# A Mamba block's output product as three float32r products, with y split by ScalarE and GpSimd

### What does this kernel compute?

```python
def _mamba2(u, in_w, conv_w, conv_b, dt_bias, A_log, D, norm_w, out_w):
    zxbcdt = u @ in_w.T                                   # 256 -> 1160
    z, xBC, dt = ...
    xBC = silu(_dwconv_causal(xBC, conv_w, conv_b))       # 4 taps
    x, Bm, Cm = ...                                       # 8 heads of 64; 64; 64
    dt = softplus(dt + dt_bias)
    dA = exp(dt * -exp(A_log))
    h0 = zeros; _, ys = scan(step, h0, ...)               # over 64 steps
    y = ys + x * D
    y = y.reshape(b, L, 512) * silu(z)
    y = y * rsqrt(mean(y * y, axis=-1, keepdims=True) + 1e-05) * norm_w
    return y @ out_w.T                                    # 512 -> 256
...
h1 = _mamba2(x_h, *mh); h2 = flip(_mamba2(flip(x_h, axis=0), *mh), axis=0)
...                                                       # the same with mv on the columns
out = concatenate([v, h], axis=-1) @ fc_w.T + fc_b
```

### What was edited?

The folded weight is kept as a high and a low float32r part. ScalarE writes the high part of y by a copy to float32r, and GpSimd writes the low part as the difference. `project_hi` and `project_lo` take the place of `project`: high y with both parts of the weight, low y with the high part of the weight, each for half of the 512 channels. Each tile of 128 tokens adds up in a PSUM bank of its own. The four copies of `xtok` are split in two pairs around the first copy of y. The rows' sums of the other pass are loaded into the output tile itself and added in place.

```diff
--- before.py
+++ after.py
@@ -1138,6 +1138,7 @@
         PR_ = bank[0:3]
         G_ = bank[3]
         YA_, YB_ = bank[4:6], bank[6:8]
+        O_ = bank[4:8]
         PAIR = SEQS // 2
         NT = TOK // P
         GR = CT + 1
@@ -1150,12 +1151,11 @@
         neghalf = sb("neghalf", [P, TT])
         win_hi, win_lo = carried.win_hi, carried.win_lo
         raw, dtt, step_of_dt, dtb, nega = carried.raw, carried.dt, carried.step, carried.dtb, carried.nega
-        wf = [sb(f"wf{d}", [P, CT, E]) for d in range(2)]
+        wf = [{n: sb(f"wf{d}_{n}", [P, CT, E], F32R) for n in ("hi", "lo")} for d in range(2)]
         cw, cb = [[sb(f"{n}{d}", shape) for d in range(2)] for n, shape in (("cw", [P, GR, TAPS]), ("cb", [P, GR]))]
         dskip, normw = [[sb(f"{n}{d}", [P, CT]) for d in range(2)] for n in ("dskip", "normw")]
         bias = sb("bias", [P, E])
         xin = [sb(f"xin{u}", [P, TT, E]) for u in range(2)]
-        pv = [sb(f"pv{u}", [P, TT, E]) for u in range(2)]
         ot = [sb(f"ot{u}", [P, TT, E]) for u in range(2)]
         xT_hi, xT_lo = sb("xT_hi", [P, KT, CHUNK], F32R), sb("xT_lo", [P, KT, CHUNK], F32R)
         cv = sb("cv", [P, GR, CHUNK])
@@ -1166,6 +1166,7 @@
         dAb = sb("dAb", [P, PAIR, NH * L])
         inj = sb("inj", [P, PAIR, NH, L])
         S = sb("S", [P, PAIR, NH * L])
+        y_ = {n: sb(f"y_{n}", [P, CT, CHUNK], F32R) for n in ("hi", "lo")}
         y = sb("y", [P, CT, CHUNK])
         ssr = sb("ssr", [P, CHUNK])
         ms, rstd = sb("ms", [P, TT]), sb("rstd", [P, TT])
@@ -1194,6 +1195,7 @@
         xtok_done, xtok_copied, g_done = sem("xtok_done"), sem("xtok_copied"), sem("g_done")
         inj_ready, scanned, s_ready = sem("inj_ready"), sem("scanned"), sem("s_ready")
         y_done, y_read, gated, squared = sem("y_done"), sem("y_read"), sem("gated"), sem("squared")
+        wf_hi_ready, y_hi_ready, y_lo_ready = sem("wf_hi_ready"), sem("y_hi_ready"), sem("y_lo_ready")
         ss_done, ss_copied, col_done, col_read, rstd_ready = (sem("ss_done"), sem("ss_copied"), sem("col_done"),
                                                               sem("col_read"), sem("rstd_ready"))
         out_done, out_read = sem("out_done"), sem("out_read")
@@ -1248,8 +1250,8 @@
                     if c == NCHUNK:
                         for u in range(2):
                             sp.wait_ge(o_stored[u], NCHUNK // 2 * 16)
-                    sp.wait_ge(out_read, TT * (c - 1))
-                    move("p", c, pv[c % 2], False, pv_loaded[c % 2])
+                    sp.wait_ge(o_stored[c % 2], io_value(c - 2))
+                    move("p", c, ot[c % 2], False, pv_loaded[c % 2])
 
             def load_decay(c):
                 if c < ALL:
@@ -1335,10 +1337,18 @@
                 need(pool, out_read, TT * c)
                 pool.tensor_tensor(rstd[:, :], ms[:, :], neghalf[:, :], ALU.pow).then_inc(rstd_ready, 1)
 
+            def y_lo(c, half):
+                need(pool, out_done, TT * c)
+                pool.wait_ge(y_hi_ready, 2 * c + half + 1)
+                s = slice(2 * half, 2 * half + 2)
+                pool.tensor_tensor(y_["lo"][:, s, :], y[:, s, :], y_["hi"][:, s, :], ALU.subtract).then_inc(y_lo_ready, 1)
+
             inject(0)
             pool.wait_ge(scanned, PAIR)
             inject(1)
             for k in range(ALL):
+                y_lo(k, 0)
+                y_lo(k, 1)
                 root(k)
                 if k + 2 < ALL:
                     pool.wait_ge(scanned, PAIR * (k + 2))
@@ -1446,16 +1456,25 @@
                                                    start=True, stop=True)
                         mm.then_inc(y_done, 1)
 
-            def project(c, t):
-                for m in range(CT):
-                    if t == 0 and m == 0:
-                        pe.wait_ge(y_read, 4 * c + 2)
-                    if t == 0 and m % 2 == 0:
-                        pe.wait_ge(gated, 2 * c + m // 2 + 1)
-                    mm = pe.matmul(YA_[t // 2][:, (t % 2) * E:(t % 2 + 1) * E], y[:, m, t * P:(t + 1) * P],
-                                   wf[way(c)][:, m, :], start=(m == 0), stop=(m == CT - 1))
-                if t % 2:
-                    mm.then_inc(out_done, 1)
+            def project_hi(c, half):
+
+                pe.wait_ge(y_hi_ready, 2 * c + half + 1)
+                for t in range(TT):
+                    if half == 0 and t % 2 == 0:
+                        pe.wait_ge(y_read, 4 * c + t + 2)
+                    for m in (2 * half, 2 * half + 1):
+                        for wn in ("hi", "lo"):
+                            pe.matmul(O_[t][:, 0:E], y_["hi"][:, m, t * P:(t + 1) * P], wf[way(c)][wn][:, m, :],
+                                      start=(m == 0 and wn == "hi"), stop=False)
+
+            def project_lo(c, half):
+                pe.wait_ge(y_lo_ready, 2 * c + half + 1)
+                for t in range(TT):
+                    for m in (2 * half, 2 * half + 1):
+                        mm = pe.matmul(O_[t][:, 0:E], y_["lo"][:, m, t * P:(t + 1) * P], wf[way(c)]["hi"][:, m, :],
+                                       start=False, stop=(m == CT - 1))
+                    if half == 1:
+                        mm.then_inc(out_done, 1)
 
             def sum_squares(c):
                 pe.wait_ge(squared, 2 * c + 2)
@@ -1495,12 +1514,12 @@
                 if k == -1:
                     fold(1)
                 if k >= 0:
-                    project(k, 0)
-                    project(k, 1)
+                    project_hi(k, 0)
+                    project_lo(k, 0)
+                    project_hi(k, 1)
                     sum_squares(k)
-                    project(k, 2)
+                    project_lo(k, 1)
                     columns(k)
-                    project(k, 3)
 
         @block.scalar
         def _(act):
@@ -1535,11 +1554,17 @@
                 act.wait_ge(conv_done, GR * c + m + 2)
                 act.activation(xc[c % 2][:, m, :], cv[:, m, :], ACT.Silu, bias=cb[way(c)][:, m:m + 1]).then_inc(x_silued, 1)
 
-            def copy_xtok(c):
+            def copy_xtok(c, half):
                 need(act, y_done, 4 * c)
-                for p in range(PAIR):
+                for p in (2 * half, 2 * half + 1):
                     act.wait_ge(xtok_done, PAIR * c + p + 1)
                     act.activation(xtok[:, p, :], PR_[XTOK_BANK[p]][:, :], ACT.Copy).then_inc(xtok_copied, 1)
+
+            def y_hi(c, half):
+                need(act, out_done, TT * c)
+                act.wait_ge(gated, 2 * c + half + 1)
+                s = slice(2 * half, 2 * half + 2)
+                act.activation(y_["hi"][:, s, :], y[:, s, :], ACT.Copy).then_inc(y_hi_ready, 1)
 
             def square(c, half):
                 act.wait_ge(gated, 2 * c + half + 1)
@@ -1603,10 +1628,15 @@
                     for n, (_, _, _, first) in enumerate(PARTS):
                         if k == first + 6:
                             copy_dAT(n, PR_[2])
-                    copy_xtok(c)
+                    copy_xtok(c, 0)
+                if k >= 0:
+                    y_hi(k, 0)
+                if c < ALL:
+                    copy_xtok(c, 1)
                 if k + 2 < ALL:
                     copy_x1(k + 2)
                 if k >= 0:
+                    y_hi(k, 1)
                     square(k, 0)
                     square(k, 1)
                     copy_sums(k)
@@ -1628,8 +1658,13 @@
             def scale_by_norm(d):
                 dve.wait_ge(folded, d + 1)
                 for m in range(CT):
-                    dve.tensor_scalar(wf[d][:, m, :], (YA_, YB_)[d][m // 2][:, (m % 2) * E:(m % 2 + 1) * E],
-                                      normw[d][:, m:m + 1], None, ALU.mult).then_inc(wf_ready, 1)
+                    dve.tensor_scalar(wf[d]["hi"][:, m, :], (YA_, YB_)[d][m // 2][:, (m % 2) * E:(m % 2 + 1) * E],
+                                      normw[d][:, m:m + 1], None, ALU.mult).then_inc(wf_hi_ready, 1)
+                for m in range(CT):
+                    dve.wait_ge(wf_hi_ready, CT * d + m + 1)
+                    dve.scalar_tensor_tensor(out=wf[d]["lo"][:, m, :], in0=(YA_, YB_)[d][m // 2][:, (m % 2) * E:(m % 2 + 1) * E],
+                                             scalar=normw[d][:, m:m + 1], in1=wf[d]["hi"][:, m, :],
+                                             op0=ALU.mult, op1=ALU.subtract).then_inc(wf_ready, 1)
 
             def zero_first_part():
                 for q in range(2):
@@ -1712,7 +1747,7 @@
 
             def add_skip(c, half):
                 if half == 0:
-                    need(dve, out_done, 2 * c)
+                    need(dve, y_lo_ready, 2 * c)
                     need(dve, squared, 2 * c)
                 for q in range(2):
                     dve.wait_ge(y_done, 4 * c + 2 * half + q + 1)
@@ -1743,9 +1778,9 @@
                     dve.wait_ge(rstd_ready, c + 1)
                     if c >= 2:
                         dve.wait_ge(o_stored[c % 2], io_value(c - 2))
```

(6 more changed lines are left out.)

### Where does the old version spend its time?

The page is one execution under the profiler, slowest core; times in us unless marked ns, Lnnn a source line. Parts: engine busy times, 40 slices in busy tenths (PEclk is TensorE's granted clock), DMA queues, the critical chain, the costliest instruction groups (busy, mean ns, idle before and its releaser), DMA issues. The chain is left out here.

```text
span 2487.2 us, 42555 instructions
## 1 busy us (share of the span) xinstructions
PE 2141.8 (86%) x16632; PEld 1396.7 (56%) x16632; DVE 2003.4 (81%) x2384; ACT 1298.0 (52%) x2834; POOL 1012.7 (41%) x513
## 2 busy tenths in 40 slices
PE   8999867776787676665999978999999999999998
PEld 7877412231232221113777756777777777777776
DVE  4426699979988999993877757888888888888886
ACT  3337467757756774541233334555555555555553
POOL 1103689979988999990110001111112111111111
PEclk9999889999999999997999998999999999999999
DMA  6668332124121212102233205232222223333332
GB/s 233 233 215 242 97 61 36 28 52 85 20 51 28 36 20 45 20 12 86 96 98 88 88 32 105 69 73 71 74 75 72 75 77 92 92 93 91 86 78 60
DMA packets 302504, 204.44 MB, mean 82 GB/s; under 512 B 202721, under 2 KB 280033, under 8 KB 297697
## 3 DMA queue, kind: packets, MB, share of 16 engines
q1 hardware_dynamic: 293600, 168.17, 27.4%
q0 software_dynamic: 8704, 33.56, 3.7%
HBM read 133.76 MB, written 67.90 MB: 81 GB/s over the span
## 5 line engine op out<-in xcount | busy, mean ns | idle before, releaser
L330 DVE TENSOR_TENSOR att_av<-att_att,att_v2ps 128x2816 f32<-128x2816 f32 (+2 forms) x288 | 775.5, 2749 | 59.5 <-PE att_bank L509 56.9
L330 POOL TENSOR_TENSOR att_av<-att_att,att_v2sb 128x1280 f32<-128x1280 f32 x256 | 744.6, 2936 | 73.7 <-PE att_bank L509 69.6
L509 PE MATMUL att_bank<-att_av,att_w 128*32 128x512 f32 x4096 | 546.9, 618 | 233.4 <-DVE att_av L330 190.2
L509 PEld LDWEIGHTS att_bank<-att_av,att_w 128*32 128x32 f32 x4096 | 136.7, 111 | 581.0 <-issue 283.4
L650 ACT ACTIVATE att_ev<-att_bank 128x512 f32<-128x512 f32 x512 | 297.3, 595 | 284.7 <-PE att_bank L509 215.3
L1693 DVE SCALAR_TENSOR_TENSOR mb_cv<-mb_bank,mb_cw,mb_cv 128x504 f32<-128x504 f32 (+2 forms) x480 | 342.7, 729 | 126.4 <-ACT mb_cv L1516 121.4
L1336 POOL TENSOR_TENSOR mb_rstd<-mb_ms,mb_neghalf 128x4 f32<-128x4 f32 x32 | 32.3, 1008 | 793.8 <-DVE mb_ms L1737 793.8
L1397 PE MATMUL mb_bank<-mb_xT_hi,dt_win_hi 128*128 128x512 f32 x576 | 242.1, 420 | 36.8 <-DVE mb_cv L1693 35.4
L1455 PE MATMUL mb_bank<-mb_wf,mb_y 128*128 128x256 f32 x1024 | 245.2, 387 | 0.8 <-DVE mb_y L1733 0.8
L1397 PE MATMUL mb_bank<-mb_xT_lo,dt_win_hi 128*128 128x512 f32 x576 | 229.2, 398 | 0.0
L1397 PE MATMUL mb_bank<-mb_xT_hi,dt_win_lo 128*128 128x512 f32 x576 | 228.8, 397 | 0.0
(11 more groups left out here) (182 smaller groups left out, 3331.6 us busy)
## 6 DMA issues: line engine op xcount, KB each, us to landing
att_xin<-in_x SPq DMA_DIRECT2D x32, 512.0 KB, 4.4
qk_t<-att_qk POOLq DMA_DIRECT2D x16, 1024.0 KB, 5.1
v<-att_vs POOLq DMA_DIRECT2D x16, 1024.0 KB, 5.2
mixed_t<-att_ev SPq DMA_DIRECT2D x1024, 8.0 KB
mb_dAb<-dA_rows SPq DMA_DIRECT2D x32, 512.0 KB, 5.6
mb_dAb<-dA_cols SPq DMA_DIRECT2D x32, 512.0 KB, 6.2
att_q<-qk_t SPq DMA_DIRECT2D x8, 1024.0 KB, 9.9
att_kb<-qk_t SPq DMA_DIRECT2D x128, 64.0 KB, 2.0
```

What stands on the lines that cost most here:

```text
L330: return eng.tensor_tensor(av[t % 2][:, :, d0:d1, :], a.unsqueeze(2).broadcast_to((P, 2, d1 - d0, N)), v2.unsqueeze(1).broadcast_to((P, 2, ...
L509: mm = pe.matmul(bank[r % NB][s * M:(s + 1) * M, :], w[i // WB % 2][:, i % WB, s, :], av[r // 2 % 2][:, i % 2, s * STRIP_D:(s + 1) * STRIP ...
```

### How fast was the old version?

| | before |
|---|---|
| median of three runs | 2487.22 us |
| the profiled execution | 2488.98 us, span 2487.2 us |
| TensorE matmuls / weight loads | 2141.8 us (86%) / 1396.7 us (56%) |
| VectorE / ScalarE / GpSimd | 2003.4 us (81%) / 1298.0 us (52%) / 1012.7 us (41%) |
| 1560 to 2020 us: TensorE, VectorE, ScalarE, GpSimd busy | 442.46, 396.56, 255.62, 79.12 us of 460 |
| 2020 to 2480 us: the same | 445.18, 387.42, 231.04, 71.79 us of 460 |
| granted TensorE clock in these two stretches | 1.00 and 0.99 |

### What happened to the run time?

Run time went up by 0.65%.

The changed kernel takes 2505.24 us (median of four runs, 2502.24 to 2506.31) against 2488.03 us (2486.73 to 2491.69) for the kernel before in the same comparison: ratio 1.0065, 95% interval 1.0047 to 1.0082. It is slower by about 17 us, where 20 us less were forecast.

What follows compares the result with a forecast made beforehand. TensorE was taken as the bound: a product saving of 1.0 to 1.4 us per chunk, cut to 0.7 by added work, gives 22 us over 32 chunks, against perhaps 3 us set-up; forecast 2467 us, range 2448 to 2486.

Steps and rivals of the forecast that it cites:

- TensorE's first sixteen matmuls cover the first subtraction: In each chunk's output product: sixteen matmuls on TensorE hide GpSimd's first subtraction, taken at about 2.1 us.
- GpSimd and VectorE can be reckoned apart: Per chunk: two GpSimd subtractions of about 2.1 us each fit in GpSimd's room; no cost entered for VectorE.
- The prediction's case for a slower kernel: Output product: each weight load needs 0.19 us, 48 make 9.1 us against 7.2, giving about 2550 us; slower had chance 0.08.
- a float32r matmul of 256 columns starts every 0.12 to 0.13 us: Output product on TensorE: 48 such matmuls take 5.8 to 6.2 us instead of 7.2, saving 1.0 to 1.4 us per chunk.
- ScalarE's two copies and the later sums cost a few tenths: Per chunk: first copy delays the next input's turning about 0.3 us, later sums are covered less; 0.7 us saving left.
- the set-up costs about 3 us: Before the chunks, once: eight more VectorE operations on the weights, perhaps 3 us.
- TensorE bounds the Mamba half: From 1560 us on TensorE waits only 28.5 us for the named engines, so its product time is paid 32 times.

### Why was the prediction wrong?

**The main cause.** GpSimd's subtraction reads two tensors of SBUF, and so do VectorE's gates (y times silu(z), in two halves for each chunk) and scans; they do not run side by side, but wait for each other. The first subtraction of a chunk starts just behind the second gate and takes 3.3 us instead of 2.4 us. Two scans that meet the subtractions take 5.11 us instead of 2.33 us, and the mean of all 128 scans goes from 1211 to 1885 ns, 86 us in all. With the subtraction left out and everything else kept the kernel took 2466.3 us instead of 2505.2 us, 39 us less. With memsets in its place, which write and read nothing and take about as long, it took 2468.1 us and the scans stayed at 1213 ns. So it is not GpSimd's being at work that collides, nor its writing. What the memsets leave out is the reading, and the arithmetic with it. This agrees with the Trainium skill, page SBUF — State Buffer, section Who interferes with whom: a VectorE instruction with two SBUF inputs contends with a GpSimd instruction that reads SBUF, not with one that only writes.

The hold-up reached the time by two paths, which the starts of TensorE's instructions tell apart. Between the first output product and the last, the changed kernel needs 34.2 us more than the one without the subtraction. Of these 19.2 us are TensorE's wait for the low part of y, 0.64 us in each chunk, in both passes. Another 11.8 us are waits of the next projection for VectorE, and they all lie in the first pass; in the second pass the stretched scans cost TensorE nothing. The last 3.2 us lie in the last chunk, where the subtraction came ahead of the gate and the gate took 3.14 us.

**That TensorE's first sixteen matmuls cover the first subtraction: the step that failed.** The sixteen take about 2.0 us, and TensorE begins them about 0.8 us after the subtraction has begun. That covers a subtraction of 2.4 or 2.5 us: in the one chunk where the gate was nearly over before the subtraction began, it took 2.47 us and TensorE did not wait. It does not cover 3.3 us, and the low product started 2.56 us behind the high one instead of 1.98 us.

**That GpSimd and VectorE can be reckoned apart: the term put at nothing.** The prediction said that ScalarE and GpSimd have room, took a subtraction at about 2.1 us, and gave VectorE no cost for it. GpSimd had room by its busy time (79 of 460 us). But a subtraction alone takes 2.4 us, in the changed kernel 3.26 us in the mean, and what it does to VectorE stood nowhere in the sum. Both steps together are 39 us for the whole kernel, against a forecast gain of 20 us. The prediction's case for a slower kernel, weight loads that do not hide, was another one.

**That a float32r matmul of 256 columns starts every 0.12 to 0.13 us: right.** The trace shows 0.12 us with a new weight load each time; the feared 0.19 us did not come. A chunk of the second pass took 29.00 us without the subtraction against 29.89 us before, 0.89 us less, where 0.7 us were forecast.

**That ScalarE's two copies and the later sums cost a few tenths: right in kind.** They are in the 29.00 us. With the sums put back between the low products the kernel took 2507.4 us, no less than 2505.2 us.

**That the set-up costs about 3 us: right in size.** From the first scaling of the folded weight to the first gate it takes 2.8 us more.

**That TensorE bounds the Mamba half: it held in the second pass and not quite in the first.** In the second pass a chunk of the changed kernel is 0.65 us longer than without the subtraction (29.65 against 29.00 us), which is TensorE's own wait for the low part. In the first pass VectorE's added time shows through. Before, VectorE was busy 397 of 460 us there, which leaves about 4 us in each of 15.4 chunks; the scans took 2.7 us of that, and the chunk was to become shorter by 0.9 us. The first pass has extra VectorE and ScalarE work for the step sizes; that this is why it suffers more is my reading and was not tried.

With the subtraction moved to VectorE the kernel took 2477.8 us, 10 us faster than before (0.9955, 0.9941 to 0.9968). TensorE's wait for the low part is gone (19.2 us of the 27.4 us gained), and the first pass still loses 9.7 us in the projection against the kernel without a subtraction, as VectorE then does 2.3 us of work more in each chunk. So the three products are a gain, and it was the engine chosen for the split that turned it into a loss. That the wait for the low part is the hold-up's doing rests on the durations in the traces; no run has a subtraction on GpSimd that meets neither gate nor scan.

### What carries over to other kernels?

Before giving work to an idle GpSimd, look in the timeline at what VectorE does at that moment, and at where its operands lie. Here VectorE's gates and scans, with two SBUF operands, and GpSimd's subtraction, which reads SBUF, stood in line for each other, each for the rest of the one that had started; VectorE's splits, with one operand in PSUM, did not (686 ns in the mean before, 687 ns after). So price the work with the wait in it, 3.3 us here and not 2.4 us, ask whether what was to cover it still does, and then ask what VectorE loses. Or let VectorE do the work: two subtractions of 1.13 us cost a chunk less here than the pair of scans that grew by 2.8 us, and TensorE did not wait.

### What was not expected of the hardware?

- The hold-up goes both ways and by whole instructions. Gate, subtraction, scan, subtraction, scan take 1.2, 2.4, 1.2, 2.4 and 1.2 us alone, 8.4 us one behind another; in the changed kernel they took 7.8 us, from 2107.89 to 2115.73 us. The two subtractions alone are 4.8 us of that.
- Shifting a like subtraction by less than half a microsecond changes its victim. Beside the kernel before it started 0.28 us ahead of the second gate, which then took 3.15 us instead of 1.23 us and lay in TensorE's path, and the kernel took 2540.8 us. In the changed kernel it starts 0.17 us behind the gate, waits for it, and then holds up the scans; only in the last chunk does it start 0.31 us ahead, and that gate takes 3.14 us.
- VectorE's 86 us more for the scans were not what cost most: in the second pass, with scans as long as in the first, TensorE's projection took no longer than without the subtraction (211.6 against 212.0 us for 15 chunks).
- A float32r matmul of 128x256 with a new weight load each time keeps a distance of 0.12 us, although each load is shown with 0.19 us.
